# Last stage: one of three products moves from VectorE to GpSimd, between its gathers

## The chip, the cores and the metric

The kernel runs on one core of a Trainium2 chip, as one launch. The metric is the time of an execution in device microseconds. Three executions of the kernel before took 4394.53 to 4398.46 us, median 4397.72 us.

## The reference, cut to what matters

The reference is a two-layer network on a graph of 6250 nodes with 256 features and 100000 edges. Each layer adds to the node features a graph convolution and a mixer, and then a mixture-of-experts block. The change touches the mixer of layer 1 alone, in the middle of which stands a linear attention on groups of 32 channels:

```python
qkv3 = jnp.transpose(t2, (1, 2, 0)).reshape(N, g, 3 * DIM, L)
q, k, v = jnp.split(qkv3, 3, axis=2)
q = jax.nn.relu(q)
k = jax.nn.relu(k)
vk = jnp.einsum('ngdl,ngel->ngde', v, k)
out = jnp.einsum('ngde,ngdl->ngdl', vk, q)
out = out / (jnp.sum(v, -1, keepdims=True) + ATT_EPS)
```

The mixer is called with one sequence position (`L` is 1) and 16 groups, so that for each node and group, with `e` running over the 32 channels, it comes to `out[d] = v[d] * sum_e(k[e]) * q[d] / (v[d] + 1e-15)`. After it come a square sum over the row (a norm), a linear map (`w_res`) and scalings by the norms.

## The kernel before, in words

The nodes are padded to `T` = 49 tiles of 128 nodes, one node per partition. The kernel has several stages; the last, `layer1_outputs`, runs from about 2570 us to the end. It does, for each node tile: the graph attention over up to 18 x 128 edges (`STEPS` = 18; rows of `att_table` are gathered from memory by their source node, scaled and summed by matmuls with one-hot matrices), the mixer, the experts, and the store.

The work of a tile is spread over five turns. Each engine has its own list of parts, written by hand (`DVE_ORDER`, `ACT_ORDER`, `PE_ORDER`); `name@k` in a list means that in turn `n` this part works for tile `n - k`. The engines meet only through semaphores, and each engine takes its list in order. Everything is unrolled in the program.

GpSimd (`block.gpsimd` from L1751 on) has no such list. It first issues the 18 gathers of tile 0. Then each turn has: five gathers (`EARLY` = 5) of the next tile, `roots(turn)`, and the other 13 gathers of that tile. A gather (L1762) is an indirect DMA of 128 rows; the buffer `messages` holds three tiles. `roots` (L1765 to L1778) raises four sums of each node to the power -0.5: the square sum of the lifted mixer rows of this tile (`norm2_ready`), that of the attention's result of the tile before (`norm3_ready`), and two of older tiles. It takes a clamp (L1771), a power (L1773) and two short operations (L1775, L1776), each behind a drain, and signals `roots_ready`.

In the mixer the parts of a tile follow each other so. TensorE lifts the tile (L2172, L2174) in two halves; ScalarE copies each half into `cat` (L1834, L1835), then squares and sums it (L1840). GpSimd makes the roots. ScalarE scales `cat` in place (L1845, L1846) and writes `divisor`, the scaled third of each group plus 1e-15 (L1848), which signals `scaled_cat`. `cat` is `[128, 16, 96]`: for each group 32 columns of q, 32 of k and 32 of v.

VectorE's `attend` (L2035 to L2047) then inverts `divisor` (L2038), sums k (L2039), and makes three products of 128 x 512: v by the sum of k (L2043), by q (L2045), by the inverted divisor (L2047). The last signals `mixed_ready`. Before the first product it waits for `mixedt_ready` and `norm3_ready` of the tile before, since `mixed` is a single buffer that TensorE transposes (L2185) and ScalarE squares (L1852). ScalarE may overwrite `cat` only after `mixed_ready`.

Other instructions of VectorE that are named below: the comparison that makes the one-hot matrices (`build`, L1922), the copy of gathered scores (L1925), the scan (L1930), the scaling of gathered rows (L1990, two halves), the normalisation (L2033) that waits for the roots, the statistics (L2025 to L2029), the gates (L2051 to L2081) and the expert product (L2085).

Of the kernel before, what the change touches and what calls it, by code (L numbers as in the profile page):

```python
# [20 lines left out]
ALU = mybir.AluOpType  # L21
# [6 lines left out]
T = (N + P - 1) // P  # L28
# [3 lines left out]
STEPS = 18  # L32
# [23 lines left out]
EARLY = 5  # L56
# [1561 lines left out]
def layer1_outputs(nc, g):  # L1618


    with ExitStack() as ctx:
# [27 lines left out]
        cat = sb("e_cat", [P, 16, 96])  # L1649
# [4 lines left out]
        k_sum, mixed, divisor = sb("e_ksum", [P, 16]), sb("e_mixed", [P, 16, 32]), sb("e_divisor", [P, 16, 32])  # L1654
# [21 lines left out]
                 "z_ready ex_ready scaled agg_done agg_ready gat_exp "  # L1676
                 "bn_ready h_in m_done m_copied norm2_ready scaled_cat mixed_ready norm3_ready mixed_turned mixedt_ready res_done "
                 "ft_ready norm4_ready tanh_ready roots_ready moments_ready xf_ready xf_turned xft_ready gates_done "
                 "hidden1 hidden1_ready hidden2 hidden2_ready hx_ready hx_turned hxt_ready gate_max gate_exp gap_ready ratio_ready "
                 "weight_ready weightt_ready expert_done result_ready").split()  # L1680
        s = {n: sem("e_" + n) for n in names}
# [70 lines left out]
        def _(pool):  # L1752
# [12 lines left out]
            def roots(turn):  # L1765
# [11 lines left out]
                pool.drain()  # L1777
                pool.sem_inc(s["roots_ready"], 1)  # L1778
            gather(0, range(STEPS))
            for turn in range(T + 3):  # L1780
                if turn + 1 < T:
                    gather(turn + 1, range(EARLY))
                roots(turn)
                if turn + 1 < T:
                    gather(turn + 1, range(EARLY, STEPS))

# [119 lines left out]
        def _(dve):  # L1906
# [6 lines left out]
            def wide(x, n):  # L1913
                return x.unsqueeze(2).broadcast_to([P, x.shape[1], n])
# [120 lines left out]
            def attend(t):  # L2035
                dve.wait_ge(s["scaled_cat"], t + 1)
                q, k, v = cat[:, :, 0:32], cat[:, :, 32:64], cat[:, :, 64:96]
                dve.reciprocal(divisor[:, :, :], divisor[:, :, :])  # L2038
                dve.reduce_sum(k_sum[:, :], k, axis=AX.X)  # L2039
                dve.drain()  # L2040
                dve.wait_ge(s["mixedt_ready"], t)
                dve.wait_ge(s["norm3_ready"], t)
                dve.tensor_tensor(mixed[:, :, :], v, wide(k_sum[:, :], 32), ALU.mult)  # L2043
                dve.drain()
                dve.tensor_tensor(mixed[:, :, :], mixed[:, :, :], q, ALU.mult)  # L2045
                dve.drain()
                dve.tensor_tensor(mixed[:, :, :], mixed[:, :, :], divisor[:, :, :], ALU.mult).then_inc(s["mixed_ready"], 1)  # L2047
# [304 lines left out]
```

## Time and profile before

| what | value |
|---|---|
| median of three executions | 4397.72 us |
| the profiled execution | 4392.37 us |
| its span | 4390.6 us |
| VectorE busy over the span | 2713.6 us, 62% |
| GpSimd busy over the span | 2228.7 us, 51% |
| TensorE matmuls busy over the span | 3282.5 us, 75% |
| mean granted TensorE clock | 0.862 of full |
| gathers of the last stage (L1762) | 882, 988.9 us, 1121 ns each |

Times are microseconds, from the span's start where they stand first in a line. DVE is VectorE, ACT ScalarE, POOL GpSimd, PE TensorE's matmuls, PEld its weight loads. A `q` behind an engine's name means its sequencer. In a timeline the first number is the start, the second the length; in brackets stands the idle time of the engine before it and what ended it, where "issue" means that it waited for nothing that the profile shows. The ends of matmuls are modelled and spans on GpSimd are rough. The share of busy time is a mean over stages; what a change in one stage is worth has to be read there.

### The profile page before, as it was taken

Reading aid. Unit: us, or ns where it says so; the run is one execution under the profiler, and the core shown is the slowest. Engines: PE = TensorE matmul, PEld = TensorE weight load, DVE = VectorE, ACT = ScalarE, POOL = GpSimd, SP = SyncE. Lnnn points to the kernel's source line nnn. Section 1 sums busy time; section 2 is a strip of 40 time slices with the busy share of each in tenths; the row PEclk is TensorE's granted clock in tenths of the full one; section 3 lists DMA queues with packets and bytes.
Section 4 is the critical chain, followed back from the end, with each engine's and each line's share of the span. In section 5 each row is a group of like instructions: output and inputs, shape, how many; then the busy total and the mean of one; then the engine's idle time right before and its main releaser. Section 6 shows DMA issues by size and latency. Waiting matters only on the chain. (4 is left out here: it accounts for less than half of the span.)

```text
span 4390.6 us, 62840 instructions
## 1 busy us (share of the span) xinstructions
PE 3282.5 (75%) x18617; PEld 2798.5 (64%) x18617; DVE 2713.6 (62%) x7767; ACT 1448.1 (33%) x3630; POOL 2228.7 (51%) x2408
## 2 busy tenths in 40 slices
PE   0297778788787876799945846777777777777877
PEld 0275666666666665688835835666666666666666
DVE  6354566566666655300057647887888887788775
ACT  0153111111111113233312334555555555555553
POOL 0002777777777750222244046666666656666660
PEclk9998999999998995999978967888888888878787
DMA  3102333333333321466634443333333333333330
GB/s 129 26 31 80 100 100 102 100 100 101 101 101 101 100 78 59 172 234 233 226 115 135 140 141 89 93 94 93 94 94 93 94 92 95 90 92 93 93 90 16
DMA packets 285954, 461.90 MB, mean 105 GB/s; under 512 B 51856, under 2 KB 207339, under 8 KB 285611
## 3 DMA queue, kind: packets, MB, share of 16 engines
q0 software_dynamic: 94752, 264.28, 21.7%
q1 hardware_dynamic: 190971, 194.83, 13.7%
q8 instruction: 110, 1.80, 0.2%
q14 instruction: 121, 0.99, 0.1%
HBM read 392.57 MB, written 72.78 MB: 106 GB/s over the span
## 5 line engine op out<-in xcount | busy, mean ns | idle before, releaser
L1762 POOL DMA_INDIRECT e_messages<-att_table,e_src x882 | 988.9, 1121 | 293.0 <-issue 293.0
L792 POOL DMA_INDIRECT b_messages<-sup_table,b_sources x882 | 855.1, 970 | 286.3 <-issue 227.0
L955 PE MATMUL b_agg<-b_messages,b_spread 128*128 128x256 f32 x1764 | 481.3, 441 | 191.8 <-DMA b_messages<-sup_table,b_sources 191.8
L955 PEld LDWEIGHTS b_agg<-b_messages,b_spread 128*128 128x128 f32 x1764 | 393.5, 226 | 279.7 <-issue 189.2
L2164 PE MATMUL e_aggps<-e_messages,e_spread 128*128 128x260 f32 x1764 | 403.2, 388 | 0.0
L2164 PEld LDWEIGHTS e_aggps<-e_messages,e_spread 128*128 128x128 f32 x1764 | 334.7, 192 | 49.6
L1273 POOL DMA_INDIRECT d_rows<-xe_table,slot_token x112 | 105.9, 945 | 408.9 <-PE d_turn L1313 259.1
L852 DVE TENSOR_SCALAR b_spread<-node,e_dst,e_weight 128x128 f32<-128x128 f32 x882 | 236.1, 357 | 104.3 <-PE b_agg L955 73.7
L1302 DVE TENSOR_TENSOR d_y<-d_down,d_w 128x512 f32<-128x512 f32 x56 | 38.8, 692 | 386.9 <-PE d_down L1334 386.9
L832 ACT COPY b_gathered<-b_agg 128x256 f32<-128x256 f32 x49 | 18.2, 372 | 723.9 <-PE b_agg L955 723.9
L1990 DVE TENSOR_TENSOR e_messages<-e_messages,e_ex 128x2304 f32<-128x2304 f32 x98 | 251.3, 2565 | 0.0
L1001 PE MATMUL b_up<-b_h1t,b_w 128*128 128x128 f32 x1568 | 188.1, 278 | 22.6 <-ACT b_h1t L837 22.6
L1334 PE MATMUL d_down<-d_w,d_hidden 128*128 128x256 f32 x896 | 202.5, 379 | 0.0
L1001 PEld LDWEIGHTS b_up<-b_h1t,b_w 128*128 128x128 f32 x1568 | 178.8, 192 | 34.2 <-ACT b_h1t L837 34.2
L1334 PEld LDWEIGHTS d_down<-d_w,d_hidden 128*128 128x128 f32 x896 | 166.2, 190 | 20.2
L1771 POOL TENSOR_SCALAR e_bounded<-e_rootin 128x4 f32<-128x4 f32 x52 | 13.9, 268 | 325.1 <-ACT e_squares L1840 273.1
L962 PE MATMUL b_down<-b_w,b_hidden 128*128 128x256 f32 x784 | 177.5, 380 | 1.7 <-ACT b_hidden L841 1.2
L2185 PE MATMUL e_f<-ident,e_mixed 128*128 128x128 f32 x196 | 49.1, 398 | 155.5 <-DVE e_mixed L2047 155.5
L2038 DVE RECIPROCAL e_divisor<-e_divisor 128x512 f32<-128x512 f32 x49 | 164.0, 3346 | 0.3
L962 PEld LDWEIGHTS b_down<-b_w,b_hidden 128*128 128x128 f32 x784 | 145.3, 190 | 19.9 <-ACT b_hidden L841 1.4
L841 ACT ACTIVATE b_hidden<-b_up,b_b 128x128 f32<-128x128 f32 x392 | 111.7, 368 | 136.6 <-PE b_up L1001 136.6
L2216 PE MATMUL e_f<-e_xft,e_xw 128*128 128x128 f32 x784 | 155.8, 383 | 0.0
(440 smaller groups left out, 7543.7 us busy)
## 6 DMA issues: line engine op xcount, KB each, us to landing
d_w<-L_ffn_down SPq DMA_DIRECT2D x56, 640.0 KB, 4.9
d_w<-L_ffn_up SPq DMA_DIRECT2D x56, 514.0 KB, 3.8
conv<-c_conv SPq DMA_DIRECT2D x49, 384.0 KB, 2.8
e_conv<-conv SPq DMA_DIRECT2D x49, 384.0 KB, 3.6
y_table<-d_y SPq DMA_DIRECT2D x56, 256.0 KB, 2.1
b_messages<-sup_table,b_sources POOLq DMA_INDIRECT x882
e_messages<-att_table,e_src POOLq DMA_INDIRECT x882
att_table<-c_table SPq DMA_DIRECT2D x49, 134.0 KB, 2.0
```

Of the source, the lines that this page charges most:

```text
L792: pool.indirect_dma_start(messages[:, b, j, :], None, g.sup_table[:, :], bass.IndirectOffsetOnAxis(ap=sources[:, b, j:j + 1], axis=0)).the ...
L841: chunk = act.activation(hidden[:, u * 4 + c, :], up_ps[u][:, c * P:(c + 1) * P], ACT.Relu, bias=b_1[:, u * 4 + c:u * 4 + c + 1])
L852: last = dve.tensor_scalar(spread[:, half, j, :], g.node[:, :], g.e_dst[:, e], g.e_weight[:, e], ALU.is_equal, ALU.mult)
L955: last = pe.matmul(agg_ps[:, 0:D], spread[:, half, j % HALF, :], messages[:, b, j, :], start=j == 0, stop=j == STEPS - 1)
L962: last = pe.matmul(down_ps[:, 0:D], hidden[:, c, :], w_2[:, c, :], start=c == 0, stop=c == FF // P - 1)
L1001: last = pe.matmul(up_ps[u][:, (o % 4) * P:(o % 4 + 1) * P], w_1[:, c, o * P:(o + 1) * P], h1_t[:, c, :], start=c == 0, stop=c == 1)
L1334: last = pe.matmul(down_ps[i % 2][:, r * D:(r + 1) * D], hidden[:, i % 2, c, r * P:(r + 1) * P], w_2[:, i % WB, c * D:(c + 1) * D], start= ...
L1762: pool.indirect_dma_start(messages[:, t % 3, j, :], None, g.att_table[:, :], bass.IndirectOffsetOnAxis(ap=g.e_src[:, t * STEPS + j:t * STE ...
L1990: dve.tensor_tensor(features, features, e.rearrange("p (j h) -> p j h", h=4).unsqueeze(3).broadcast_to([P, HALF, 4, 64]), ALU.mult)
L2038: dve.reciprocal(divisor[:, :, :], divisor[:, :, :])
L2164: last = pe.matmul(agg_ps[:, 0:D + 4], spread[:, j, :], messages[:, t % 3, j, 0:D + 4], start=j == 0, stop=j == STEPS - 1)
L2216: last = pe.matmul(f_ps[0][:, e * P:(e + 1) * P], x_w1[:, e, c, :], xf_t[:, c, :], start=c == 0, stop=c == 1)
```

## The change

GpSimd gets a new part, `product(t)`, behind the sixth of the 13 gathers that follow the roots. It multiplies q by v into `mixed`. VectorE's `attend` keeps the reciprocal, the sum of k and two products: `mixed` by the sum of k, and by the inverted divisor. The waits for the single buffer `mixed` go to GpSimd; VectorE waits for the new semaphore `product_ready` instead. In the last tile's turn there are no gathers, and the product stands directly behind the roots.

```diff
+            def product(t):
+                pool.wait_ge(s["scaled_cat"], t + 1)
+                pool.wait_ge(s["mixedt_ready"], t)
+                pool.wait_ge(s["norm3_ready"], t)
+                pool.tensor_tensor(mixed[:, :, :], cat[:, :, 0:32], cat[:, :, 64:96], ALU.mult).then_inc(s["product_ready"], 1)
             gather(0, range(STEPS))
             for turn in range(T + 3):
                 if turn + 1 < T:
                     gather(turn + 1, range(EARLY))
                 roots(turn)
                 if turn + 1 < T:
-                    gather(turn + 1, range(EARLY, STEPS))
+                    gather(turn + 1, range(EARLY, EARLY + 6))
+                if turn < T:
+                    product(turn)
+                if turn + 1 < T:
+                    gather(turn + 1, range(EARLY + 6, STEPS))
...
             def attend(t):
                 dve.wait_ge(s["scaled_cat"], t + 1)
-                q, k, v = cat[:, :, 0:32], cat[:, :, 32:64], cat[:, :, 64:96]
+                k = cat[:, :, 32:64]
                 dve.reciprocal(divisor[:, :, :], divisor[:, :, :])
                 dve.reduce_sum(k_sum[:, :], k, axis=AX.X)
                 dve.drain()
-                dve.wait_ge(s["mixedt_ready"], t)
-                dve.wait_ge(s["norm3_ready"], t)
-                dve.tensor_tensor(mixed[:, :, :], v, wide(k_sum[:, :], 32), ALU.mult)
-                dve.drain()
-                dve.tensor_tensor(mixed[:, :, :], mixed[:, :, :], q, ALU.mult)
+                dve.wait_ge(s["product_ready"], t + 1)
+                dve.tensor_tensor(mixed[:, :, :], mixed[:, :, :], wide(k_sum[:, :], 32), ALU.mult)
                 dve.drain()
                 dve.tensor_tensor(mixed[:, :, :], mixed[:, :, :], divisor[:, :, :], ALU.mult).then_inc(s["mixed_ready"], 1)
```

## Rows read from the trace of the kernel before

**Rows 1.** Busy time in a stretch: PE, PEld, DVE, ACT, POOL; clock, DMA.

```profile
2735.80:4263.10 1527.30, 1204.84 (x7570) 1032.05 (x7568) 1225.32 (x3269) 809.31 (x1893) 940.95 (x947) 0.81 0.34 93
```

**Rows 2.** Waits from 2735 to 4292: us in total, times, longest.

```profile
POOL e_bounded L1771 <- ACT e_squares L1840: 254.6, 44, 6.5
...
DVE e_run L1930 <- ACT e_rowst L1796: 72.5, 44, 1.7
POOL e_root L1773 <- issue: 72.0, 44, 1.9
...
DVE e_xf L2033 <- POOLq L1777: 46.7, 44, 1.3
...
DVE e_hidx L2085 <- PE e_f L2224: 22.2, 38, 1.2
```

**Rows 3.** Timeline of one turn: start, length, engine, line.

```profile
3509.89 0.63 ACT L1852 ACTIVATE e_squares<-e_mixed 128x512 bf16<-128x512 f32 x1 [4.77 <-DVE e_mixed L2047]
...
3520.01 0.41 DVE L2033 TENSOR_SCALAR e_xf<-e_xrows,e_mv,e_root 128x256 f32<-128x256 f32 x1 [1.03 <-POOLq L1777]
...
3543.79 0.69 DVE L2045 TENSOR_TENSOR e_mixed<-e_mixed,e_cat 128x512 f32<-128x512 f32 x1
3544.56 0.69 DVE L2047 TENSOR_TENSOR e_mixed<-e_mixed,e_divisor 128x512 f32<-128x512 f32 x1
3544.84 1.23 POOL L1762 DMA_INDIRECT e_messages<-att_table,e_src  x1 [0.30 <-issue]
...
3551.75 0.24 POOL L1771 TENSOR_SCALAR e_bounded<-e_rootin 128x4 f32<-128x4 f32 x1 [5.69 <-ACT e_squares L1840]
```

**Rows 4.** VectorE by line in the steady stretch: busy, mean ns, idle before.

```profile
L2043 DVE TENSOR_TENSOR e_mixed<-e_cat,e_ksum 128x512 f32<-128x512 f32 x43 | 29.8, 692 | 6.5 <-issue 0.5
```

**Rows 5.** GpSimd by line over the span, the same columns.

```profile
L393 POOL COPY nodes<-a_xn 128x256 f32 x46 | 18.4, 401 | 178.6 <-DVE a_xn L430 178.6
...
L1776 POOL TENSOR_TENSOR e_length<-e_bounded,e_root 128x1 f32<-128x1 f32 x52 | 9.9, 190 | 3.3
```

**Rows 6.** Timeline of GpSimd in layer 0's edge stage.

```profile
1601.02 0.96 POOL L792 DMA_INDIRECT b_messages<-sup_table,b_sources  x1 [0.30 <-issue]
1601.99 0.61 POOL L798 TENSOR_TENSOR b_rs<-b_mv,b_exponent 128x1 f32<-128x1 f32 x1
1602.77 1.03 POOL L792 DMA_INDIRECT b_messages<-sup_table,b_sources  x1 [0.17 <-issue]
```

**Rows 7.** Timeline around the place where the product will stand.

```profile
3524.38 0.72 ACT L1848 ACTIVATE e_divisor<-e_cat,e_tiny 128x512 f32<-128x512 f32 x1
...
3529.52 0.95 POOL L1762 DMA_INDIRECT e_messages<-att_table,e_src  x1 [0.30 <-issue]
...
3531.11 0.15 DVE L2029 TENSOR_SCALAR e_rootin<-e_mv 128x1 f32<-128x1 f32 x1
...
3532.03 0.19 DVE L2065 TENSOR_TENSOR e_gap<-e_top 128x1 f32<-128x1 f32 x1
```

**Rows 8.** Timeline of the one turn whose last gather met L1922.

```profile
3367.97 2.55 DVE L1922 TENSOR_TENSOR e_spreadh<-node,e_dst 128x2304 bf16<-128x2304 f32 x1
3368.85 2.50 POOL L1762 DMA_INDIRECT e_messages<-att_table,e_src  x1 [0.30 <-issue]
...
3374.23 0.24 POOL L1771 TENSOR_SCALAR e_bounded<-e_rootin 128x4 f32<-128x4 f32 x1 [2.88 <-ACT e_squares L1840]
```

**Rows 9.** Timeline of the stage's first turns.

```profile
2633.08 0.24 POOL L1771 TENSOR_SCALAR e_bounded<-e_rootin 128x4 f32<-128x4 f32 x1
2635.69 1.05 POOL L1773 TENSOR_TENSOR e_root<-e_bounded,e_exponent 128x4 f32<-128x4 f32 x1 [2.37 <-issue]
...
2703.91 0.41 DVE L2033 TENSOR_SCALAR e_xf<-e_xrows,e_mv,e_root 128x256 f32<-128x256 f32 x1 [4.25 <-POOLq L1777]
```

**Rows 10.** The chain that ended last, in order of time.

```profile
4326.01 0.70 DVE e_mixed L2047
```

**Rows 11.** Timeline of GpSimd near the end, no gathers in between.

```profile
4327.93 1.04 POOL L1773 TENSOR_TENSOR e_root<-e_bounded,e_exponent 128x4 f32<-128x4 f32 x1
```

More of the change, by code:

```diff
@@ L1676, in layer1_outputs @@
                  "z_ready ex_ready scaled agg_done agg_ready gat_exp "
-                 "bn_ready h_in m_done m_copied norm2_ready scaled_cat mixed_ready norm3_ready mixed_turned mixedt_ready res_done "
+                 "bn_ready h_in m_done m_copied norm2_ready scaled_cat product_ready mixed_ready norm3_ready mixed_turned mixedt_ready res_done "
                  "ft_ready norm4_ready tanh_ready roots_ready moments_ready xf_ready xf_turned xft_ready gates_done "
```

## The prediction

> **What bounds the kernel now.** The page comes first (its busy times stand in the table above): over the whole span VectorE is busy 62%, GpSimd 51% and TensorE 75%. No engine is full, so the share of busy time decides nothing and the last stage has to be read by itself. Its steady part runs from the roots at 2735.80 to those at 4263.08: 43 turns in the stretch of [rows 1], 1527.3 / 43 = 35.52 us each. There VectorE is busy 1225.32 / 43 = 28.5 us a turn, GpSimd 940.95 / 43 = 21.9.
>
> Then the waits [rows 2]. VectorE has three: for ScalarE's copy before the scan (72.5 / 44 = 1.65 us a turn), for GpSimd's roots before the normalisation (1.06), and for TensorE before the expert product (22.2 / 44 = 0.50). Together 3.2 us; with the 28.5 busy, what is left of the turn are some 4 us of short gaps behind the drains. GpSimd waits 5.8 us a turn for ScalarE's squares.
>
> The question is whether VectorE's first two waits would swallow what is saved ahead of them. The timeline of one turn answers it [rows 3]. ScalarE's square of `mixed` starts at 3509.89, after 4.77 us of waiting for the last product of the attention (L2047). Behind that product come, one after the other, ScalarE's copy, TensorE's second lift, ScalarE's next copy, the wide square, GpSimd's roots and VectorE's normalisation (3520.01); the scan hangs on ScalarE's queue behind the same square. Everything that VectorE waits for in this stretch was itself released by L2047. From 3520.01 VectorE works through to the end of the next L2047, 3544.56 + 0.69 = 3545.25, with only the 0.5 us wait for TensorE, and the square follows at once. 3520.01 - 3509.89 = 10.12 and 3545.25 - 3520.01 = 25.24 make 35.36 us: this loop through L2047 is the turn. An instruction taken out of `attend` ahead of L2047 shortens it by its full length. TensorE's side path to the expert product starts from VectorE's own work after 3520.01, so it moves along.
>
> **What VectorE loses.** One of three products of 128x512, 692 ns [rows 4], with the gap behind its drain: the starts 3543.79 and 3544.56 [rows 3] are 0.77 apart. Two waits before the first product become one; that product stands 6.5 / 43 = 0.15 us behind the reduction [rows 4], where a drain alone takes 0.77 - 0.69 = 0.08, so a wait costs 0.07 at most, and I take 0.03. That is 0.80 us a turn (bounds 0.77 and 0.85). The reciprocal and the reduction stay.
>
> **What GpSimd gains.** One two-input product of 128x512, after the sixth gather behind the roots. No row has one. Low end: a one-input copy of 256 elements takes 401 ns, a two-input operation on one element 190 [rows 5], so 0.82 ns an element and 190 + 512 x 0.82 = 0.61 us. If two inputs are read one after the other it is 1.03 us, with the write in turn as well 1.45. Dear end: 2.5 us, the longest that a GpSimd instruction took in a steady turn [rows 8]. I take 1.1, near the middle case. What a compute instruction costs between gathers shows in layer 0 [rows 6]: a 0.61 us operation begins 0.01 us behind one gather, the next gather 0.17 behind it, 1.75 us after the one before where 1.25 is usual (0.95 and 0.30 [rows 7]), and takes 1.03 for 0.95. So 0.58 us for 0.61: insertion costs about its length. I charge 1.15 us.
>
> The Trainium skill (GPSIMD Engine Reference, Performance versus the Vector engine) has `tensor_tensor` on 2048 fp32 elements at 4497 ns on GpSimd, twice VectorE's; by length that estimate would be 1.12 us here, and the sum would not change. No row shows it.
>
> Its waits are free. `scaled_cat` comes at the end of L1848, 3524.38 + 0.72 = 3525.10; the sixth gather ends at 3529.52 + 0.95 = 3530.47 [rows 7]. `mixedt_ready` and `norm3_ready` concern the node tile before and are given ahead of the roots (that square starts at 3509.89 [rows 3]). Behind the product 12 gathers are queued, seven of the next tile and five of the one after, and then the roots. VectorE needs the seven only at the next tile's `build`, some 15 us later. No DMA of SP's queue is touched.
>
> **Do the roots stay on time?** The last gather of a turn ended at 3544.84 + 1.23 = 3546.07, the next roots began at 3551.75 [rows 3]. Shifted by 1.15 it falls into VectorE's one-hot comparison (L1922, 2.55 us). One turn shows this [rows 8]: a gather issued at 3368.85 under L1922 lasted to 3371.35, 0.83 us behind the end of L1922. With L1922 0.8 us earlier than now (it follows the attention; then about 3544.7 to 3547.2) the last gather ends at 3548.1, or, if the one before it is caught too, at 3549.3. The squares are ready at 3551.75 - 0.80 = 3550.95. So 1.6 to 2.9 us remain of 5.7. In [rows 8] 2.88 remained, and the power (L1773) came with its usual gap: 72.0 / 44 = 1.64 us behind L1771 on average and 1.9 at most, this turn included [rows 2]. Without any rest it came 2.37 behind [rows 9], 0.74 us later. So the roots are late only if less than about 0.75 us remains. The cover holds for an insertion of up to about 2.5 us; beyond it each microsecond more goes into the loop.
>
> **The first turns are different.** In turns 1 to 3 GpSimd has no rest: the roots follow the gathers directly (2633.08, no idle time [rows 9]), and at 2703.91 VectorE still waited 4.25 us for them. Three products lie ahead of these roots; they cost 3 x 1.15 = 3.4 us, and what VectorE saves in the attentions of tiles 0 to 2 ends in its wait. The gain counts in the other 49 - 3 = 46 tiles. The last counts as well: L2047 at 4326.01 stands in the final chain [rows 10].
>
> **Sum.** -46 x 0.80 + 3.4 = -36.8 + 3.4 = -33.4 us. The profiled execution took 4392.37 us (span 4390.6 and 1.8 around it), so 4359.0. The median shown is 4397.72, 5.35 higher: 4364.3 for it.
>
> **The port.** A gather stands still while VectorE runs an instruction with two inputs [rows 8]; the opposite, VectorE behind a GpSimd instruction that reads for 1.1 us, is in no row. The product would run from 3530.5 to 3531.6. VectorE then has the statistics (one input), a 128x1 `tensor_scalar` at 3531.11 and its next two-input instruction at 3532.03 [rows 7], 0.4 us after the product's end. If even the `tensor_scalar` is held, it is for 0.5 us, and the wait for TensorE that follows (0.50 [rows 2]) mostly hides it. Not hidden at all it leaves 0.30 us a turn: -46 x 0.30 + 3.4 = -10.4, 4387.
>
> The Trainium skill (SBUF — State Buffer, Who interferes with whom) says that a VectorE instruction with two SBUF inputs and a GpSimd instruction that reads SBUF block each other, the first holding the port to its end. The stalled gather agrees; by that rule the product would hold up VectorE too, which is rival C.
>
> **Rivals.**
> A: partial gain. At the end of the kernel, with no gathers before, the power follows L1771 without the 1.63 us (4327.93 [rows 11], no idle time); a hand-over of such a size may strike the product too. With 3.2 us inserted the last gather ends near 3549.3 + 1.25 = 3550.6, 0.4 us remain, the roots are 0.4 late: 46 x -0.40 + 3 x 3.2 = -8.8, 4389. For it: the 1.63 is unexplained. Against: layer 0's 0.01 and 0.17. The uncovered port (4387) belongs here, milder forms lie up to 4373.
> B: no gain, 4398: the saved 0.8 us turns up in another wait of the loop, such as that for TensorE. Against: 0.50 us there now, and its chain starts within the part that moves.
> C: slower. The product holds VectorE at the port. It decides from where the stall, less 0.50 of cover, exceeds 0.80: if the product ends after 3531.11 + 1.30 = 3532.4, a length of 1.9 us, with the `tensor_scalar` held, or 2.8 us if only the instruction at 3532.03 is. At 2.5 us: stall 1.9, less 0.50 and 0.80 is +0.6, x 46 = 27.6, and 3 x 2.5 = 7.5: +35, 4433. For it: VectorE stops GpSimd, so something is shared. Against: it needs a length well over two reads' 1.03 us.
>
> **How the numbers follow.** Forecast 0.66, own range 4355 to 4373: the product's 0.61 to 1.45 us moves only the first turns (1.5 us down, 1 up), the saving's bounds 2.3 down and 1.4 up, the rest is the spread of runs (4 us) and a port partly covered. A 0.18, B 0.07, C 0.09. About 0.2%, 9 us, is what a measurement of this kernel can tell from none, so 4389 and lower is faster: the forecast and 0.15 of A, 0.81; same 0.03 of A and B, 0.10; slower C, 0.09. The range 4354 to 4390 takes in A and leaves out B, C and a little of the rest.
>
> **What would show it.** Right: 34.7 us between roots; a product of 0.9 to 1.4 us; GpSimd's wait for the squares down from 5.7 to 1.6 to 2.9 us, with L1773 still 1.63 behind L1771; the last gather of a turn stretched to 2 us or more; VectorE's first two waits unchanged at 1.65 and 1.06; the first three turns about 1 us longer. Wrong: a product over 1.9 us, a long `tensor_scalar` or gap beside it (C, or the port), steady roots directly behind a gather (A), a wait of VectorE for `product_ready`. If the turn stays at 35.5 with a shorter `attend`, the loop through L2047 was not the bound.

## The result and the profile after

The changed kernel is slower by 13 us, 0.3%: 4408.26 us (median of 8 executions, 4404.96 to 4411.29) against 4395.11 for the kernel before in the same series, a ratio of 1.003 with a 95% interval of 1.0019 to 1.0041. The prediction was 4364.3, with 4354 to 4390 as its range. The profiled execution has a span of 4403.2 us, 12.6 more than before; its mean granted TensorE clock is 0.858 of full, before 0.862.

The loss lies in the steady turns. The roots of two turns 42 turns apart start at 2738.00 and 4241.96, so that a turn takes 35.81 us, where it took 35.52. The stretch between them, in the columns of [rows 1], is:

```profile
2738.00:4241.96 1503.96, 1198.83 (x7391) 1019.58 (x7391) 1234.05 (x3151) 799.72 (x1849) 1054.83 (x967) 0.81 0.33 92
```

VectorE is busy 1234.05 / 42 = 29.4 us a turn. It was busy 28.5 before and has lost an instruction of 0.69, so about 1.6 us came back. The granted clock of the stretch, 0.81 of 2.4 GHz, is that of [rows 1]. The instructions of VectorE and of GpSimd's product by line, in the columns of [rows 4], show where:

```profile
L2032 DVE SCALAR_TENSOR_TENSOR e_xrows<-e_ft,e_radius,e_gat 128x256 f32<-128x256 f32 x42 | 84.6, 2014 | 3.6
L2051 DVE TENSOR_TENSOR e_mixed<-e_mixed,e_ksum 128x512 f32<-128x512 f32 x42 | 29.1, 693 | 3.1
L2067 DVE TENSOR_SCALAR e_gate<-e_gatee,e_gates 128x4 f32<-128x4 f32 x42 | 12.9, 308 | 3.6 <-issue 0.4
L1783 POOL TENSOR_TENSOR e_mixed<-e_cat 128x512 f32<-128x512 f32 x42 | 53.8, 1281 | 0.9
```

L2032 is the last sum of the layer's convolution (L2023 in the kernel before), an operation with two tensors as inputs. Its rows in the kernel before, over the steady stretch and in the turn of [rows 7]:

```profile
L2023 DVE SCALAR_TENSOR_TENSOR e_xrows<-e_ft,e_radius,e_gat 128x256 f32<-128x256 f32 x43 | 20.9, 485 | 3.7
3529.79 0.49 DVE L2023 SCALAR_TENSOR_TENSOR e_xrows<-e_ft,e_radius,e_gat 128x256 f32<-128x256 f32 x1
```

Before it took 485 ns on average; now it takes 2014, 1.53 us more a turn. One turn in time order shows what it meets:

```profile
3502.99 0.22 DVE L2030 SCALAR_TENSOR_TENSOR e_radius<-e_tanh,e_root 128x1 f32<-128x1 f32 x1
3503.02 0.95 POOL L1762 DMA_INDIRECT e_messages<-att_table,e_src  x1 [0.30 <-issue]
3503.30 2.27 DVE L2032 SCALAR_TENSOR_TENSOR e_xrows<-e_ft,e_radius,e_gat 128x256 f32<-128x256 f32 x1
3503.99 1.28 POOL L1783 TENSOR_TENSOR e_mixed<-e_cat 128x512 f32<-128x512 f32 x1
3505.43 1.00 POOL L1762 DMA_INDIRECT e_messages<-att_table,e_src  x1 [0.16 <-issue]
3505.99 0.43 DVE L2034 BATCH_NORM_STATS2 e_stats<-e_xrows 128x6 f32<-128x256 f32 x1 [0.42 <-issue]
...
3519.53 3.26 POOL L1762 DMA_INDIRECT e_messages<-att_table,e_src  x1 [0.30 <-issue]
```

L2032 starts at 3503.30, 0.69 us ahead of the product's recorded start, and ends at 3505.57, 0.30 behind the product's end at 3505.27. In 38 of the 49 turns it starts 0.68 to 0.70 ahead and takes 2.26 or 2.27. It waits for nothing beforehand: it has started, and stands still. And it stands still from a time at which the trace still shows a gather on GpSimd.

The waits of the changed kernel from 2735 to 4292, with the same columns as [rows 2]:

```profile
POOL e_bounded L1771 <- ACT e_squares L1849: 127.0, 44, 5.7
...
POOL e_root L1773 <- issue: 74.0, 44, 2.5
DVE e_run L1939 <- ACT e_rowst L1805: 72.4, 44, 1.7
...
DVE e_xf L2042 <- POOLq L1777: 49.0, 44, 1.9
...
DVE e_hidx L2091 <- PE e_f L2230: 1.4, 2, 1.1
```

Three of them answer to [rows 2] almost unchanged (1.68, 1.65 and 1.11 us a turn). GpSimd's rest ahead of the roots (its idle time before the clamp L1771) fell from 5.8 to 2.9 us: the last gather of a turn now falls under VectorE's one-hot comparison and takes 2.9 us on average (3.26 in the turn above), before 1.25. VectorE's wait for TensorE went from 22.2 us in all to 1.4: it took in 0.47 us a turn of the stall. L2030 is held too in some turns, and its mean rose from 202 to 285 ns. The balance of a turn is then -0.80 for the product, +1.53 at L2032, +0.08 at L2030 and -0.47 of wait: +0.34, and 35.81 - 35.52 = 0.29 was measured.

### The profile page after: what moved, and what is told of

Its sections match the earlier page's. It is cut to its first block and busy times, and to the rows that moved or that the text cites. A ratio compares the mean times of both kernels' runs of the same rounds, so it can differ in the third digit from the quotient of the medians.

```text
span 4403.2 us, 62791 instructions
## 1 busy us (share of the span) xinstructions
PE 3313.3 (75%) x18617; PEld 2815.2 (64%) x18617; DVE 2754.5 (63%) x7718; ACT 1458.3 (33%) x3630; POOL 2376.9 (54%) x2457
## 5 line engine op out<-in xcount | busy, mean ns | idle before, releaser
L1762 POOL DMA_INDIRECT e_messages<-att_table,e_src x882 | 1073.7, 1217 | 286.3 <-issue 286.0
L1999 DVE TENSOR_TENSOR e_messages<-e_messages,e_ex 128x2304 f32<-128x2304 f32 x98 | 251.3, 2564 | 0.0
L2047 DVE RECIPROCAL e_divisor<-e_divisor 128x512 f32<-128x512 f32 x49 | 164.0, 3347 | 0.4
L2222 PEld LDWEIGHTS e_f<-e_xft,e_xw 128*128 128x128 f32 x784 | 158.2, 308 | 0.0
L1598 PEld LDWEIGHTS c_conv<-c_pairt,c_wconv 128*128 128x128 f32 x1176 | 151.3, 206 | 4.7
```

What stands on the lines that cost most here:

```text
L1598: last = pe.matmul(out, w_conv[:, c, o * P:(o + 1) * P], pair_t[:, b, 2 + c, :], start=c == 0, stop=c == 1)
L1762: pool.indirect_dma_start(messages[:, t % 3, j, :], None, g.att_table[:, :], bass.IndirectOffsetOnAxis(ap=g.e_src[:, t * STEPS + j:t * STE ...
L1999: dve.tensor_tensor(features, features, e.rearrange("p (j h) -> p j h", h=4).unsqueeze(3).broadcast_to([P, HALF, 4, 64]), ALU.mult)
L2222: last = pe.matmul(f_ps[0][:, e * P:(e + 1) * P], x_w1[:, e, c, :], xf_t[:, c, :], start=c == 0, stop=c == 1)
```

## Experiments

Each ran on one chip with the kernel before, at 4394.1 to 4395.2 us. Times of a turn are mean distances between the clamps (L1771) over the first 42 steady turns of the profiled execution. The kernels with the copy, with the product one gather later and with the extra drain were executed once, and executions of one kernel spread by 5 to 11 us; what they show stands in their rows. The theory after the first profile: GpSimd's product holds back every instruction of VectorE that needs a second way into SBUF, and it does so from before its recorded start. Rivals: GpSimd's longer queue delays something else; the stall comes from the order of the work and not from reading; the removed product was never worth 0.8 us.

### Without the product on GpSimd

```diff
-                pool.tensor_tensor(mixed[:, :, :], cat[:, :, 0:32], cat[:, :, 64:96], ALU.mult).then_inc(s["product_ready"], 1)
+                pool.sem_inc(s["product_ready"], 1)
...
-                dve.tensor_tensor(mixed[:, :, :], mixed[:, :, :], wide(k_sum[:, :], 32), ALU.mult)
+                dve.tensor_tensor(mixed[:, :, :], cat[:, :, 64:96], wide(k_sum[:, :], 32), ALU.mult)
```

> Leaves out the product of q and v on both engines: GpSimd only signals product_ready at its place, VectorE multiplies v by the sum of k and then by the inverted divisor. It is the gain on VectorE without the cost on GpSimd. Theory (the loop through the attention is the turn, the loss of the changed kernel is VectorE held at the SBUF port): no stretched instruction on VectorE, a turn of 35.52 - 0.80 = 34.7 us, about 37 us faster than before (0.991 to 0.992). Rival (VectorE's shortening never reached the loop, something else adds the time): about as before, 35.5 us a turn.

Measured: 4353.4 us, ratio 0.9906 (0.9889 to 0.9922). The turn takes 34.70 us, 0.82 below before, L2032 takes 489 ns, and these are its waits:

```profile
DVE e_xf L2042 <- POOLq L1777: 51.0, 45, 2.0
...
DVE e_hidx L2091 <- PE e_f L2230: 21.3, 37, 1.1
```

What was predicted for VectorE's side holds: the instruction comes out of the turn with its whole length, and no other wait takes its place.

### The product on GpSimd beside all three on VectorE

```diff
-                pool.tensor_tensor(mixed[:, :, :], cat[:, :, 0:32], cat[:, :, 64:96], ALU.mult).then_inc(s["product_ready"], 1)
+                pool.tensor_tensor(scrap[:, :, :], cat[:, :, 0:32], cat[:, :, 64:96], ALU.mult).then_inc(s["product_ready"], 1)
...
+                dve.drain()
+                dve.tensor_tensor(mixed[:, :, :], mixed[:, :, :], cat[:, :, 0:32], ALU.mult)
```

(VectorE's first product reads v from `cat`, as above.)

> GpSimd makes the product at the place of the changed kernel, but into a buffer that nobody reads; VectorE keeps all three products. It is the cost on GpSimd without the gain. Port theory: the scalar_tensor_tensor into e_xrows takes about 2.27 us instead of 0.49; of the 1.78 us, 0.5 vanish in the wait for TensorE, so a turn of 35.52 + 1.2 = about 36.6 us, 45 to 60 us slower than before. Rival (the stall comes from the new waits or from the later gathers, not from the product itself, or it costs nothing beside the covered wait): no stretched instruction, at most 5 us slower.

Measured: 4441.78 us, ratio 1.0107 (1.009 to 1.0124), a turn of 36.53 us. The same sum (here L2033) stands still as in the changed kernel:

```profile
L2033 DVE SCALAR_TENSOR_TENSOR e_xrows<-e_ft,e_radius,e_gat 128x256 f32<-128x256 f32 x42 | 83.8, 1995 | 4.3 <-issue 0.9
```

So the product on GpSimd alone costs 36.53 - 35.52 = 1.01 us a turn, with the work of VectorE that of the kernel before. The gain of 0.82 and the cost of 1.01 add up to 0.19 a turn; 0.29 was measured. GpSimd's rest is 5.3 us here, with the product, and 2.9 in the kernel without it: the last gather of a turn takes 1.3 us here and 2.8 there. So the rest fell less by the length of the product than by VectorE's comparison, which comes earlier and meets the last gather.

### A memory fill in the product's place

```diff
-                pool.tensor_tensor(mixed[:, :, :], cat[:, :, 0:32], cat[:, :, 64:96], ALU.mult).then_inc(s["product_ready"], 1)
+                pool.memset(mixed[:, :, :], 0.5).then_inc(s["product_ready"], 1)
```

The factors q and v are left out of the output.

> As the changed kernel, but GpSimd fills mixed with a constant at that place (it writes and reads nothing), so the product of q and v is left out. Port theory, read side: an instruction that reads nothing doesn't hold VectorE's second input; no stretched instruction, 30 to 38 us faster than before. Rival (any GpSimd instruction of this length behind a gather holds VectorE, or the write side is what is shared): the scalar_tensor_tensor is stretched to over 1.2 us, and the time is within 15 us of before.

Measured: 4352.57 us, ratio 0.9904 (0.9888 to 0.9921). The fill only writes 128x512. It comes where the product came, and the instruction with two inputs does not stand still beside it:

```profile
3513.57 0.48 DVE L2032 SCALAR_TENSOR_TENSOR e_xrows<-e_ft,e_radius,e_gat 128x256 f32<-128x256 f32 x1
3514.24 0.54 POOL L1783 MEMSET e_mixed<- 128x512 f32 x1
```

L2032 takes 487 ns on average. Of the small instructions with one tensor, single ones are held for up to 0.3 us: in one turn an L2067 started 0.06 us behind the fill's record and took 0.52 us, to the fill's end. In time the fill and an instruction more in GpSimd's list are free. What costs is that the product reads.

### A copy in the product's place

```diff
-                pool.tensor_tensor(mixed[:, :, :], cat[:, :, 0:32], cat[:, :, 64:96], ALU.mult).then_inc(s["product_ready"], 1)
+                pool.tensor_copy(mixed[:, :, :], cat[:, :, 0:32]).then_inc(s["product_ready"], 1)
```

> GpSimd only copies q into `mixed` in place of the product, at the same place: the factor v is left out of the output. One input instead of two, 512 elements read and 512 written. The memory fill at this place (write only) held nothing. If any GpSimd instruction that reads SBUF holds VectorE, the scaling at L2032 is still held, from its start to the copy's end, 1.3 to 2.2 us instead of 0.48, and the time is 4385 to 4408. If it takes two inputs on GpSimd too, L2032 stays at 0.48 and the time is that of the kernel with the product left out, 4350 to 4360 us.

Measured: 4360.47 us in one execution, the time of the case without a hold, though L2032 is held. The turn takes 34.77 us.

```profile
3446.39 0.94 DVE L2032 SCALAR_TENSOR_TENSOR e_xrows<-e_ft,e_radius,e_gat 128x256 f32<-128x256 f32 x1
3447.06 0.73 POOL L1783 COPY e_mixed<-e_cat 128x512 f32<-128x512 f32 x1
3447.41 0.43 DVE L2034 BATCH_NORM_STATS2 e_stats<-e_xrows 128x6 f32<-128x256 f32 x1
```

One input holds VectorE as well, but in nearly all turns for 0.46 us only (L2032's median is 0.95 instead of 0.48) and not to the end of the copy's record: L2032 is done at 3447.33, 0.46 us ahead of it. The expectation of a hold to the copy's end was wrong for these. In the two turns in which L2032 started behind the copy's record (by 0.09 and 0.12 us) it took 0.82 and 0.80 and ended 0.29 behind the copy's end, as it does with the product. The time is low because the held 0.46 us disappears in the wait for TensorE, of which 2.3 us in all remain: the cover that the prediction counted on exists, and is worth about 0.45 us a turn.

### One gather later

```diff
-                    gather(turn + 1, range(EARLY, EARLY + 6))
+                    gather(turn + 1, range(EARLY, EARLY + 7))
...
-                    gather(turn + 1, range(EARLY + 6, STEPS))
+                    gather(turn + 1, range(EARLY + 7, STEPS))
```

> The changed kernel with the product one gather later, behind the seventh. Theory of the early start (the product begins to hold the port about 0.25 us after the gather before it has begun, some 0.7 us ahead of where the profile has it begin): scalar_tensor_tensor L2032 is free (0.49 us), and the 128x4 tensor_scalar L2067, which starts 0.2 to 0.5 us ahead of the product's record, takes 1.5 us or more, up to the product's end. Rival (the port is held only in the recorded interval): L2067 takes 0.3 us, and the first instruction with two inputs after the recorded start, L2071, is held about 1 us.

Measured: 4388.6 us in one execution, a turn of 35.34 us. L2032 is free, and the next candidate is caught:

```profile
3531.06 0.55 DVE L2032 SCALAR_TENSOR_TENSOR e_xrows<-e_ft,e_radius,e_gat 128x256 f32<-128x256 f32 x1
3533.05 1.64 DVE L2067 TENSOR_SCALAR e_gate<-e_gatee,e_gates 128x4 f32<-128x4 f32 x1 [0.38 <-issue]
3533.36 1.30 POOL L1783 TENSOR_TENSOR e_mixed<-e_cat 128x512 f32<-128x512 f32 x1
```

L2067 has one tensor as input and four columns, takes 0.29 us in the kernel before (286 ns on average), starts 0.31 ahead of the product's record and ends with it. In most turns of this kernel it takes 1.64 us, 1495 ns on average. That is a stall of 1.21 us a turn, less 0.45 of cover, against a gain of 0.80: no change should be left, and 35.34 is 0.18 below before. So the stall is not bound to L2032; it finds whatever of this sort starts in the place. How far ahead the place begins shows in the turns that just missed it. One of the changed kernel:

```profile
3324.90 0.48 DVE L2032 SCALAR_TENSOR_TENSOR e_xrows<-e_ft,e_radius,e_gat 128x256 f32<-128x256 f32 x1
...
3325.66 1.28 POOL L1783 TENSOR_TENSOR e_mixed<-e_cat 128x512 f32<-128x512 f32 x1
```

L2032 started 0.76 ahead and took its 0.48; 0.70 ahead it is held. The edge is not sharp: an L1970 (two inputs, 128x4) that started 0.66 ahead ran free in the changed kernel, and one that started 0.64 ahead was held for 1.8 us in this one.

### GpSimd idle ahead of the product

```diff
+                pool.drain()
                 pool.tensor_tensor(mixed[:, :, :], cat[:, :, 0:32], cat[:, :, 64:96], ALU.mult).then_inc(s["product_ready"], 1)
```

> The changed kernel with a drain of GpSimd directly ahead of the product. Early start: behind the drain the product can't run under the gather, so L2032 is free (0.49 us) as it starts ahead of the gather's end; what VectorE starts after that (L2067 or L2071) is held to the product's end. Rival (the product is not started early): the drain changes nothing for L2032, which stays at 2.27 us, if the product's record starts 0.7 us behind it.

Measured: 4437.33 us in one execution, a turn of 36.29 us. It separates the start of the hold from the record. The product now has 101.1 / 43 = 2.4 us ahead of it, on average, in which nothing of GpSimd is recorded (in the changed kernel it follows the gather within 0.02):

```profile
3527.02 0.23 DVE L1958 TENSOR_TENSOR e_pickedsum<-e_picked 128x72 f32<-128x72 f32 x1
3527.16 0.17 DVE L1959 TENSOR_SCALAR e_absent<-e_picked 128x18 f32<-128x18 f32 x1
3527.31 1.26 POOL L1784 TENSOR_TENSOR e_mixed<-e_cat 128x512 f32<-128x512 f32 x1 [2.68 <-issue]
3527.41 1.26 DVE L1961 TENSOR_TENSOR e_pickedsum<-e_pickedsum,e_picked 128x72 f32<-128x72 f32 x1
3528.72 0.99 POOL L1762 DMA_INDIRECT e_messages<-att_table,e_src  x1 [0.15 <-issue]
```

L1958, with two inputs, starts 0.29 ahead of the record and takes its usual 0.23. In other turns of this kernel L1961 starts 0.22, 0.43 and 0.65 ahead and takes 0.23 too. Behind a gather, starts 0.31 to 0.64 ahead were held, and L2032 at 0.70. So behind a drain the hold begins with the record, and behind a gather it begins about 0.7 us sooner, while the trace still shows the gather. Instructions that start just behind the record are held until about its end whether they have two inputs or one: L1961, and in a few turns a 128x4 copy (L1956, 1.25 us for 0.17) and a 128x18 `tensor_scalar` (L1959, 1.25 for 0.17). The `tensor_reduce` of 128x72 (L1965) started 0.20 and 0.31 behind it and kept its 0.28. The drain has a second cost: GpSimd's rest is used up (12.3 us in all), and VectorE's wait for the roots grows to 104.3 / 43 = 2.4 us.

### The product beside the reciprocal

If reading is the cost, the product belongs where VectorE does something with one input for long: the reciprocal of 128x512 takes 3.35 us. Three kernels put it there, for the tile of the turn before. The first (called e4_moved15 in the expectations) issues it behind the 15th gather after the roots of that turn, the 13 that follow them and two of the five early ones:

```diff
                 if turn + 1 < T:
-                    gather(turn + 1, range(EARLY))
-                roots(turn)
+                    gather(turn + 1, range(2))
+                if 1 <= turn <= T:
+                    product(turn - 1)
                 if turn + 1 < T:
-                    gather(turn + 1, range(EARLY, EARLY + 6))
-                if turn < T:
-                    product(turn)
+                    gather(turn + 1, range(2, EARLY))
+                roots(turn)
                 if turn + 1 < T:
-                    gather(turn + 1, range(EARLY + 6, STEPS))
+                    gather(turn + 1, range(EARLY, STEPS))
```

> The whole product on GpSimd, but two gathers into the next turn (behind the fifteenth gather since the roots), where VectorE runs its 3.35 us reciprocal and then the reduction, both with one input. Port theory: no instruction of VectorE is stretched by more than 0.3 us, the turn is 34.7 us in the steady part, the first turns about 1.3 us longer each; 4360 to 4368 where before is 4395 to 4398 (ratio 0.992). Rival (VectorE is held wherever the product stands, also in one-input instructions): the reciprocal takes 4.5 us or more and the time is about that of the changed kernel. Second rival: product_ready comes too late for the first product of attend, a new wait of up to 0.5 us a turn and half the gain.

Measured: 4397.93 us, ratio 1.0008 (0.9998 to 1.0017), a turn of 35.43 us. The stall is gone (L2032 takes 488 ns) and the gain with it. The rows of one turn:

```profile
3549.35 3.35 DVE L2047 RECIPROCAL e_divisor<-e_divisor 128x512 f32<-128x512 f32 x1
3551.94 1.27 POOL L1783 TENSOR_TENSOR e_mixed<-e_cat 128x512 f32<-128x512 f32 x1
3553.32 0.69 DVE L2051 TENSOR_TENSOR e_mixed<-e_mixed,e_ksum 128x512 f32<-128x512 f32 x1
...
3561.28 0.25 POOL L1771 TENSOR_SCALAR e_bounded<-e_rootin 128x4 f32<-128x4 f32 x1 [1.63 <-ACT e_squares L1849]
3563.76 1.04 POOL L1773 TENSOR_TENSOR e_root<-e_bounded,e_exponent 128x4 f32<-128x4 f32 x1 [2.24 <-issue]
```

and its waits from 2735 to 4292:

```profile
POOL e_root L1773 <- issue: 97.9, 44, 3.0
...
POOL e_bounded L1771 <- ACT e_squares L1849: 76.0, 44, 2.9
DVE e_xf L2042 <- POOLq L1777: 74.9, 44, 2.5
...
DVE e_mixed L2051 <- POOL e_mixed L1783: 11.6, 33, 1.8
```

Two new costs stand there. VectorE waits for the product, 11.6 / 44 = 0.26 us a turn. And the power (L1773) comes 97.9 / 44 = 2.23 us behind the clamp instead of 1.68, with which VectorE's wait for the roots rises from 1.11 to 1.70: 0.59 a turn. Together 0.85, as much as the gain. GpSimd's rest ahead of the clamp was 1.7 us on average here, 2.9 in the changed kernel. In the four turns of this stretch with a rest of 2.9 us the gap was 1.63; in all but one of the others, with 1.4 to 1.65, it was 1.9 to 3.0.

A third cost lies ahead of the steady turns, in the first three turns of the stage (waits from 2603 to 2747):

```profile
DVE e_mixed L2051 <- POOL e_mixed L1783: 23.7, 3, 9.8
```

In the kernel before GpSimd has no rest there, and now VectorE waits for a product that stands behind 15 gathers. The steady turns begin at 2745.51, 9.7 us later than before (2735.80), where the expectation had about 1.3 us for each of these turns.

Then four early gathers in place of five (`EARLY` = 4), with one of them ahead of the product (e8_early4_15):

> e4_moved15 with EARLY = 4: fourteen gathers stand behind the roots and four ahead of them, the product still behind the fifteenth. Theory (what ate the gain in e4_moved15 are the roots: with 1.6 us left of GpSimd's rest the power came 2.2 us behind L1771 instead of 1.63, so VectorE waited 1.7 us instead of 1.06 for them): the rest grows by about 1.25 us, the gap returns to 1.63, a turn of 35.45 - 0.6 = 34.85 us, 20 to 28 us faster than before (ratio 0.994 to 0.9955). Rival (the gap grows because of the product, wherever it stands, or the port costs small pieces all over the turn): 35.3 us or more a turn, as before.

Measured: 4396.9 us, ratio 1.0008 (0.9999 to 1.0018). The expectation was mistaken in itself: GpSimd issues 18 gathers between one product and the next with either `EARLY`, so this is the same sequence as before it, and it measures the same: rest 77.3 us in all, power 97.9, roots 73.3.

The same with the product one gather earlier, behind the 14th:

> As e8_early4_15, with the product behind the fourteenth gather, at the start of VectorE's reciprocal. The wait for product_ready (0.26 us a turn in e4_moved15) goes too, if VectorE's scalar_tensor_tensor of the expert product (L2093) isn't caught by the product: it ended 0.3 us after the gather's start in e4_moved15, and in the changed kernel an instruction that started 0.27 us or more after that start was held. Not caught: 34.7 us a turn, 28 to 35 us faster (0.992 to 0.994). Caught in every turn: L2093 takes 2.2 us and the time is about as before.

Measured: 4395.01 us, ratio 1.0000 (0.9991 to 1.001), a turn of 35.38 us. The wait for the product is gone (0.5 us in all), while the power's gap went to 106.8 / 44 = 2.43 us and the wait for the roots to 83.4 / 44 = 1.90. So removing the wait for the product brought next to nothing; what eats the gain there is the lateness of the roots.

### One gather fewer, with the product moved and without it

To give GpSimd its rest back, the 18th gather of each tile is left out in two kernels, the one that moved the product beside the reciprocal and the kernel before. As the gather that is left out is one of those between roots and product, the product stands behind 14 gathers there:

```diff
+            pool.memset(messages[:, :, STEPS - 1, :], 0.0).then_inc(s["zeroed"], 1)
...
                 for j in steps:
+                    if j == STEPS - 1:
+                        continue
...
-                dve.wait_ge(messages_in[t % 3], STEPS * uses(t, 3))
+                dve.wait_ge(messages_in[t % 3], (STEPS - 1) * uses(t, 3))
```

> The kernel with the product behind ten gathers after the roots (turn 35.45 us, nothing held), with the last of the 18 gathers of each tile left out and its rows filled with zeros once: the messages of the 18th step are missing in the output. GpSimd gets about 1.25 us more rest ahead of the roots. My theory is that there the gain of 0.8 us a turn was eaten by GpSimd's lack of rest: the power 2.23 us behind the clamp instead of 1.63, and VectorE's wait for the roots up by as much. Then the rest goes from 1.6 to about 2.9, the power comes 1.63 to 1.7 behind the clamp, the turn falls to 34.8 to 35.0, and the time is 20 to 30 us below the kernel before. Rival: the gain was lost elsewhere (the wait for the product ahead of L2051, other short gaps); then the turn stays at 35.3 to 35.45 and the time within 8 us of the kernel before.

> The control: the kernel before with the same gather of each tile left out and its rows filled with zeros. Its rest is 5.8 us and the power 1.64 us behind the clamp, so by my theory the steady turns don't change (35.5 us), and only the first three turns, where GpSimd has no rest, gain 1.25 us each: 3 to 6 us below the kernel before, ratio 0.9985 to 0.9995. If a gather costs more in itself (it holds up the other engines' instructions or the DMA queues), the turn falls here too, by 0.1 us or more, and the time by over 8 us.

(The first of them says ten gathers where it is 14.)

Measured: with the product moved 4360.2 us, ratio 0.9918 (0.9903 to 0.9934), a turn of 34.62 us; the control 4386.54, ratio 0.9981 (0.9972 to 0.999), a turn of 35.45. With 18 gathers the kernels with the product moved took 4397.93 us (behind the 15th) and 4395.01 (behind the 14th), beside 4395.18 and 4394.1 for the kernel before. The same move of the product is worth nothing with 18 gathers and 4386.54 - 4360.2 = 26.3 us with 17. The kernels with one gather fewer leave the messages of the 18th step out of the output. The rows of the kernel with the product moved and 17 gathers:

```profile
L1777 POOL TENSOR_TENSOR e_root<-e_bounded,e_exponent 128x4 f32<-128x4 f32 x44 | 46.0, 1044 | 71.9 <-issue 71.9
L1775 POOL TENSOR_SCALAR e_bounded<-e_rootin 128x4 f32<-128x4 f32 x44 | 12.5, 284 | 133.8 <-ACT e_squares L1853 133.8
```

Its rest is 133.8 / 44 = 3.0 us and the power's gap 1.63 again on average, VectorE's wait for the roots 48.0 / 45 = 1.07, and L2038 (the same sum as L2032) takes 485 ns. VectorE's wait for the product in the first three turns stays, 19.5 us in all. A row each of the control and of the kernel before, where only 13 gathers stand ahead of the roots of the last tile's turn, shows that the gap has a part that goes by the number of gathers:

```profile
4256.57 1.04 POOL L1777 TENSOR_TENSOR e_root<-e_bounded,e_exponent 128x4 f32<-128x4 f32 x1 [1.55 <-issue]
...
4299.89 1.04 POOL L1773 TENSOR_TENSOR e_root<-e_bounded,e_exponent 128x4 f32<-128x4 f32 x1 [1.22 <-issue]
```

In all runs, with a rest of 2.5 us or more, it is nearly always 1.63 us where 18 gathers were issued since the roots before, 1.55 for 17, 1.30 for 14, 1.22 for 13, 1.14 for 12 and 0.15 for none: 0.08 us each. In the kernel with the extra drain it is 0.73 where 7 of 13 gathers stand behind that drain, so the count starts anew at a drain. So one gather fewer explains 0.08 us of the gap by itself; the other half microsecond between 2.23 and 1.63 goes with the rest.

The missing gather itself is worth 8 us in the control, of which 5.85 were gained ahead of the steady turns (their first clamp stands at 2729.95, before at 2735.80), where GpSimd has no rest; 3 to 6 us were expected.

### Half of the product on each engine

The last kernel keeps the place beside the reciprocal (behind the 14th gather, `EARLY` = 4) and halves GpSimd's part:

```diff
-                pool.tensor_tensor(mixed[:, :, :], cat[:, :, 0:32], cat[:, :, 64:96], ALU.mult).then_inc(s["product_ready"], 1)
+                pool.tensor_tensor(mixed[:, 0:8, :], cat[:, 0:8, 0:32], cat[:, 0:8, 64:96], ALU.mult).then_inc(s["product_ready"], 1)
...
                 dve.reciprocal(divisor[:, :, :], divisor[:, :, :])
+                dve.wait_ge(s["mixedt_ready"], t)
+                dve.wait_ge(s["norm3_ready"], t)
+                dve.tensor_tensor(mixed[:, 8:16, :], cat[:, 8:16, 0:32], cat[:, 8:16, 64:96], ALU.mult)
```

> GpSimd makes half of the product of q and v (128x256), behind the 14th gather, so that it runs beside VectorE's reciprocal; VectorE makes the other half (128x256) between the reciprocal and the sum of k. VectorE saves about half of 0.77 us a turn, 0.35 to 0.42; GpSimd's insertion is 0.7 to 0.9 us, so that its rest ahead of the roots stays at 2.2 us or more and the power at 1.63 to 1.8 us behind the clamp. Then the time is 13 to 18 us below the kernel before, ratio 0.996 to 0.997. Rival: VectorE's half has two inputs and comes while GpSimd's half still runs; then it is held for 0.3 us or more, or the roots are late by as much, and the time is within 6 us of the kernel before.

Measured: 4379.87 us (median of 5 executions), ratio 0.9963 (0.9949 to 0.9976), a turn of 35.03 us: faster than both kernels, by 0.49 us a turn where 0.35 to 0.42 was expected, and within the expected 13 to 18 us in time (14.8). VectorE's wait for the product in the first three turns (16.4 us in all) takes back a part. One turn:

```profile
3540.20 3.35 DVE L2047 RECIPROCAL e_divisor<-e_divisor 128x512 f32<-128x512 f32 x1
3540.79 0.95 POOL L1762 DMA_INDIRECT e_messages<-att_table,e_src  x1 [0.30 <-issue]
3541.76 0.74 POOL L1783 TENSOR_TENSOR e_mixed<-e_cat 128x256 f32<-128x256 f32 x1
3542.66 0.99 POOL L1762 DMA_INDIRECT e_messages<-att_table,e_src  x1 [0.16 <-issue]
3543.46 0.36 DVE L2050 TENSOR_TENSOR e_mixed<-e_cat 128x256 f32<-128x256 f32 x1
...
3552.44 0.25 POOL L1771 TENSOR_SCALAR e_bounded<-e_rootin 128x4 f32<-128x4 f32 x1 [2.88 <-ACT e_squares L1849]
```

The product lies wholly under the reciprocal, which keeps its 3.35 us; the distance of the gathers around it is 1.87 instead of 1.25 us, an insertion of 0.62; and 2.88 us of rest remain, so that the power follows at its 1.63. This kernel has all 18 gathers, so it also bears out the rest without a gather left out.

## Why the prediction was wrong

**The loop through L2047: right.** With the product gone from both engines the turn is 34.70 us and the time 4353.4. 46 x 0.80 = 36.8 us was forecast for that part, 41.8 were measured.

**What VectorE loses, 0.80 us a turn: right.** 35.52 - 34.70 = 0.82.

**What GpSimd gains: right.** The product is recorded at 1.28 us for 1.1 (range 0.61 to 2.5). The gathers around it stand 3505.43 - 3503.02 = 2.41 us apart instead of 1.25: an insertion of 1.16, where 1.15 was charged. Its waits cost nothing except in the last tile.

**The first turns: right in kind, the size too large.** Three clamps come without rest, and the steady turns begin 2.2 us later than before (2738.00, 2735.80), where 3.4 was forecast; the first three turns are 0.4 to 0.6 us longer each, where about 1 was.

**The roots on time: the rest right, the threshold wrong.** 1.6 to 2.9 us of rest were forecast, 2.9 remained, the last gather was stretched as forecast, and VectorE's first two waits hardly moved. But "late only if less than about 0.75 us remains" was drawn from one row without rest and fell: at 1.7 us of rest on average the roots were 0.6 us late each turn, at 2.9 they were not. So the cover was smaller than the 2.5 us of insertion that the step allowed. It did not decide this kernel; it decided every version that moved the product later.

**The port: the step that failed.** It says "The product would run from 3530.5 to 3531.6" and looks only at what VectorE starts from then on. The kernel before has its L2023 at 3529.79 to 3530.28, ahead of that window and under the gather at 3529.52. The hold begins under that gather, about 0.7 us ahead of the product's record. L2032 starts 0.28 us behind the gather's start and stands still for 2.27 - 0.48 = 1.79 us. The term "held for 0.5 us, and the wait for TensorE that follows mostly hides it" was mis-sized: 1.5 us of stall on average, against a cover that was sized rightly (0.50 forecast, 0.47 used). Put with its measured size into the prediction's sum: 46 x (-0.80 + 1.53 + 0.08 - 0.47) + 3.4 = 19 us; 13 were measured.

The Trainium skill (SBUF — State Buffer, Who interferes with whom) says that a VectorE instruction with two SBUF inputs contends with a GpSimd instruction that reads, not with one that only writes, and that copies and `tensor_scalar` can contend too. The stalls beside the product, L2032's 487 ns beside the memory fill, and the held L2067 agree. The prediction cited the rule and gave it to rival C, but did not count it in its sum, because it put the two instructions at different times.

The Trainium skill (GPSIMD Engine Reference, Instruction dispatch) says that consecutive Pool instructions are no barrier between GpSimd's cores, each of which begins the next as soon as it has finished its share. That fits the hold that begins under the gather and vanishes behind a drain; that the cores do this here is an inference from those starts, as no row shows a single core.

**Rival C happened, by another door.** It made the product's end decide, "a length of 1.9 us" or more, and priced it at +35. A length of 1.28 was enough, because the instruction that was caught stood ahead of the product's record and not behind it. Its chance of 0.09 rested on the length alone. Rival A's threshold was wrong too, as above; rival B's wait for TensorE grew nowhere.

**What stays open.** With enough rest the power's gap goes by the number of gathers; it stays open why it grows to 2.2 us at a rest of 1.7 and about 2.4 at none. The kernels with 17 gathers and with half of the product show that the rest decides, not how. Why a one-input read on GpSimd holds VectorE for 0.46 us only when VectorE's instruction started ahead of it was not taken further, nor why a `tensor_scalar` of one column (L2038) is not held where one of four columns is.

## What to carry to other kernels

Before work that reads is given to GpSimd, list what VectorE starts not only during it but during the gather ahead of it: here a sum of two tensors in SBUF that started there stood still to the product's end. Such work was free under a long one-input operation of VectorE, here a reciprocal of 3.35 us that hid 0.74 us of product. Look at the first turns too: a later place cost 16 to 24 us of waiting there. And an engine that rests is not idle capacity to the last microsecond: find out how the next thing it does depends on the rest, here with one gather fewer, before spending it.

## What the runs showed of the hardware

- A GpSimd product of 128x512 fp32 with two inputs is recorded at 1.28 us behind a gather, at 1.26 behind a drain, and at 1.78 in the last tile (4321.58), where a two-input operation of VectorE (L1999) had started before it and ran for another 0.65 us. It pushes the next gather back by 1.16. The held instructions show it at work for 2.0 us: from about 0.7 ahead of its record to 1.28 behind.
- Held beside it: operations with two tensors of 128x1, 128x4, 128x72 and 128x256, and with one tensor a 128x4 and a 128x18 `tensor_scalar` and a 128x4 copy. Not held: `bn_stats` (0.43 us), the reciprocal of 128x512 (3.35), a `tensor_reduce` of 128x72 (0.28), a `tensor_scalar` of 128x1 (0.15). A GpSimd copy of 128x512 held a two-input operation that started ahead of its record for 0.46 us, a fill of 128x512 for none; a 128x4 `tensor_scalar` was held by the fill once, for 0.3 us.
- The gap from GpSimd's first short instruction after gathers to its next one, with a drain between them, goes by the number of gathers since the roots before: 0.15 us for none, 1.22 for 13, 1.63 for 18, whether the rest ahead of it was 2.9 us or 5.7. With 18 gathers and less rest it is longer: 2.2 after 1.7 on average, 2.2 to 2.4 after none in the kernel before.
